# A language-model tower on one core: producers one block further ahead in two stages, and a changed first half of the attention search with a rearranged attention prologue

**Trace summary.** One profiled execution on the slowest core, in us unless ns is written; L12 is line 12 of the kernel. 1 busy time (PEld: TensorE's weight loads), 2 busy tenths in 40 slices (PEclk: granted clock), 3 DMA queues, 4 the chain that ended last, 5 costly groups with the idle time before them and its releaser, 6 DMA issues. The chain is left out here.

```text
span 1778.2 us, 27163 instructions
## 1 busy us (share of the span) xinstructions
PE 1239.0 (70%) x10371; PEld 912.9 (51%) x10371; DVE 1090.6 (61%) x2362; ACT 707.7 (40%) x1109; POOL 420.8 (24%) x412
## 2 busy tenths in 40 slices
PE   4789355867769586785867847799688232777774
PEld 2566244645546455463655524467466221666664
DVE  3543565877777777777687754443477757655531
ACT  3444333454534445343454412444565440223221
POOL 7700000000000000000000000750232701588887
PEclk9989756888968779787787857899777555898898
DMA  5400000000000000000000000000011302233332
GB/s 78 52 1 1 6 1 1 1 1 1 1 2 1 1 1 1 2 1 1 1 1 1 2 1 1 12 0 0 9 36 42 98 10 55 40 56 61 60 56 35
DMA packets 52348, 32.62 MB, mean 18 GB/s; under 512 B 15616, under 2 KB 48384, under 8 KB 52224
## 3 DMA queue, kind: packets, MB, share of 16 engines
q0 software_dynamic: 16128, 15.02, 6.7%
q1 hardware_dynamic: 36096, 15.89, 3.3%
HBM read 17.00 MB, written 13.89 MB: 17 GB/s over the span
## 5 line engine op out<-in xcount | busy, mean ns | idle before, releaser
L1205 POOL CAST at_cp<-at_cn 128x128 f32<-128x128 bf16 x64 | 16.8, 296 | 962.7 <-DVE at_cn L740 760.1
L747 DVE TENSOR_TENSOR at_ee<-ps,at_ee 128x1024 f32<-128x1024 f32 x128 | 150.8, 1219 | 66.6 <-PE ps L946 64.6
L1103 ACT ACTIVATE at_ee<-ps 128x2048 f32<-128x2048 f32 x64 | 120.1, 1877 | 76.4 <-PE ps L899 76.1
L1953 ACT ACTIVATE ex_ht<-ps,ex_bs 128x256 f32<-128x256 f32 x160 | 66.8, 470 | 204.6 <-PE ps L1904 198.8
L1782 POOL DMA_INDIRECT out_dram<-ex_yw,gather_i x80 | 127.9, 1599 | 39.6 <-issue 22.2
L946 PE MATMUL ps<-at_wm,at_ctm 32*128 32x256 f32 x1024 | 108.5, 434 | 30.4 <-DVE at_wm L760 17.1
L899 PE MATMUL ps<-at_qf,at_kf 32*128 32x256 f32 x1024 | 88.7, 466 | 41.1 <-ACT at_ee L1103 26.1
L1767 POOL DMA_INDIRECT ex_xg<-expert_rows,gather_i x80 | 80.2, 1002 | 99.7 <-DVE gather_i L1817 75.6
L920 PE MATMUL ps<-at_ee,at_cp 128*32 128x256 f32 x1024 | 98.5, 550 | 5.2 <-ACT at_mt L1127 5.2
L946 PEld LDWEIGHTS ps<-at_wm,at_ctm 32*128 32x128 f32 x1024 | 71.6, 204 | 58.2 <-DVE at_ee L747 27.1
L674 DVE TENSOR_REDUCE at_hi<-ps 128x64 f32<-128x2048 f32 x32 | 73.3, 2291 | 42.3 <-PE ps L863 42.3
(11 more groups left out here) (295 smaller groups left out, 2828.1 us busy)
## 6 DMA issues: line engine op xcount, KB each, us to landing
out_dram<-x SPq DMA_DIRECT2D x16, 256.0 KB, 2.3
expert_rows<-ro_xh SPq DMA_DIRECT2D x16, 256.0 KB, 2.4
ex_we<-in_ew_dram SPq DMA_DIRECT2D x16, 256.0 KB, 3.5
ex_xg<-expert_rows,gather_i POOLq DMA_INDIRECT x80, 2.5
out_dram<-ex_yw,gather_i POOLq DMA_INDIRECT x80, 3.3
x<-in_emb_dram,f_ids POOLq DMA_INDIRECT x64, 3.7
f_w<-in_W_dram SPq DMA_DIRECT2D x4, 256.0 KB, 3.2
const<-in_consts_dram SPq DMA_DIRECT2D x1, 567.5 KB, 3.8
```

The source lines that it names most:

```text
L747: nc.vector.tensor_tensor(e2, ps[:, j:j + 2, :].rearrange("p b w -> p (b w)"), e2, ALU.mult)\
L1103: nc.scalar.activation(ee[:, b % 2, t, :, :].rearrange("p h w -> p (h w)"), ps[:, 4:8, :].rearrange("p b w -> p (b w)"), ACT.Exp).then_inc ...
```

**Starting point.**

| what | value |
|---|---|
| median of 3 runs | 1776.26 us (1769.29 to 1785.31) |
| profiled execution, its own time | 1780.27 us |
| its span | 1778.2 us |
| mean granted TensorE clock | 0.802 |
| busy: PE, DVE, ACT, POOL | 1239.0, 1090.6, 707.7, 420.8 us |
| first layer, 100 to 120 us | PE busy 16.49 of 20 us, granted clock 0.91 |
| attention prologue, 260 to 280 us | PE busy 9.14, DVE 8.54, ACT 13.00 of 20 us |
| last search, 1020 to 1040 us | PE busy 0.78, DVE 18.34 of 20 us |
| recurrence, 1340 to 1360 us | PE busy 18.11 of 20 us, granted clock 0.78 |
| one counting pass of the search (L708) | 476 ns mean, x144 |

**Task.**

```python
h = emb[x] + pos
x1, x2 = h, 0
for l in range(2):
    y1 = x1 + lsh_attention(layer_norm(x2), Wqk[l], Wv[l], Wo[l], rots[l])
    y2 = x2 + gelu(layer_norm(y1) @ W1[l] + b1[l]) @ W2[l] + b2[l]
    x1, x2 = y1, y2
h = (x1 + x2) / 2                       # x2 = 0 in layer 0: its attention is one constant row

# lsh_attention, 8 heads of 16, 4 hashes, 64 buckets, 256 positions to a sequence
rot     = einsum(qk, rots)
buckets = argmax(concat([rot, -rot]))
order   = argsort(buckets)              # stable
# attention inside windows of 64 sorted positions, each with the window before it

# recurrence over a sequence, n = normalized h
k, p = split(n_norm @ W_gh)
z = sigmoid(k);  g = where(p >= 0, p + 0.5, sigmoid(p))
state[t] = (1 - z[t]) * state[t-1] + z[t] * g[t]
h = h + state + n

# then 8 experts, top 2 of them for each row, with a capacity, added to h
```

**Patch.** In the first layer VectorE normalizes three blocks ahead, not two, and takes the reciprocal root of a group ahead of the normalization that needs it. In the recurrence TensorE makes the gates two blocks ahead of the states that it turns back, not one; there are three sets of gate tiles, not two, and four turned inputs, not three. In the attention search the rounds of 32, 16 and 8 give way to seven counting passes against the fixed bounds 8, 16, ..., 56, whose counts give low and below at once; the rounds of 4, 2 and 1 stay. In the attention prologue the weights of the projection are loaded first, with a semaphore of their own, group 1 is projected into the banks 0 to 3 right after the first rotation of group 0, and its squares and guards go between the hash steps of group 0; the first mark now waits for that projection, since `hits` and `lt` share memory.

```diff
--- before.py
+++ after.py
@@ -459,14 +459,15 @@
                         root(1)
+                        norm(2)
                         for i in range(NBLK):
-                            if i + 2 < NBLK:
-                                norm(i + 2)
+                            if i % 2 == 1 and i // 2 + 2 < NGR:
+                                root(i // 2 + 2)
+                            if i + 3 < NBLK:
+                                norm(i + 3)
                             residual(i)
                             if i % 2 == 0 and i // 2 + 2 < NGR:
                                 group(i // 2 + 2)
-                            if i % 2 == 1 and i // 2 + 2 < NGR:
-                                root(i // 2 + 2)
...
+                eighth, ok8, part8 = psb("eighth", [P, 7]), psb("ok8", [P, 3, 7]), psb("part8", [P, 3, 7])
...
-                K_HASH, K_SEARCH, K_FRONT = 3, 47, 2
+                K_HASH, K_SEARCH, K_FRONT = 3, 36, 2
...
-                WLOADS = 16 * (1 + 1 + 2 + H)
+                QVLOADS, WLOADS = 16 * 3, 16 * (1 + H)
...
-                        sp.wait_ge(s_zero, 1)
-                        sp.dma_start(wo[:], a["Wo"][1]).then_inc(s_wload, 16)
-                        sp.dma_start(wqv[:, P:2 * P], a["Wv"][1]).then_inc(s_wload, 16)
+                        sp.dma_start(wqv[:, P:2 * P], a["Wv"][1]).then_inc(s_qvload, 16)
                         src = a["Wqk"][1].rearrange("p (j e d) -> p j e d", e=2, d=DH)
                         for e in range(2):
                             sp.dma_start(wqv[:, e * 64:(e + 1) * 64].rearrange("p (j d) -> p j d", d=DH), src[:, :, e, :])\
-                                .then_inc(s_wload, 16)
+                                .then_inc(s_qvload, 16)
+                        sp.dma_start(wo[:], a["Wo"][1]).then_inc(s_wload, 16)
+                        sp.wait_ge(s_zero, 1)
...
                         def mark(g, p, first=False):
                             m = g * GB + p
-                            if not first:
+                            if first:
+                                dve.wait_ge(s_qv, 4)
+                            else:
                                 dve.wait_ge(s_ht, m)
                             nc.vector.tensor_tensor(hits, rot, lo_[:].unsqueeze(2).broadcast_to((P, 2 * XR, NK)),
                                                     ALU.is_equal).then_inc(s_hit, 1)
...
-                            bit = NBUCKET // 2
-                            nc.vector.memset(low, 0.0)
-                            link(nc.vector.memset(below, 0.0))
+                            for k in range(7):
+                                ins = nc.vector.tensor_scalar(flags[:, k % 4, :], rows, 8.0 * (k + 1), None, ALU.is_lt,
+                                                              ALU.add, accum_out=eighth[:, k:k + 1])
+                                if k == 3:
+                                    link(ins)
+                            link(ins)
+                            counts8 = eighth[:].unsqueeze(1).broadcast_to((P, 3, 7))
+                            link(nc.vector.tensor_tensor(ok8[:], counts8, C("ranks").unsqueeze(2).broadcast_to((P, 3, 7)),
+                                                         ALU.is_le))
+                            nc.vector.tensor_reduce(low, ok8[:], AX.X, ALU.add)
+                            link(nc.vector.tensor_tensor(part8[:], ok8[:], counts8, ALU.mult))
+                            nc.vector.tensor_scalar(low, low, 8.0, None, ALU.mult)
+                            link(nc.vector.tensor_reduce(below, part8[:], AX.X, ALU.max))
+                            if 8 in at:
+                                at[8]()
+                            bit = 4
                             while bit >= 1:
                                 if bit in at:
                                     at[bit]()
...
-                        for t in (cp, vp_, q_tm, k_tm):
+                        for t in (q_tm, vp_, k_tm, cp):
...
                         for p in range(GB):
                             extremes(0, p)
                             mark(0, p, first=(p == 0))
-                        search(0, 0, {4: lambda: squares(1), 1: lambda: guards(1)})
+                            if p == 1:
+                                squares(1)
+                            elif p == 2:
+                                guards(1)
+                        search(0, 0, {})
...
-                        def project(g):
+                        def project(g, at=4):
                             for n in range(2):
                                 pe.wait_ge(s_xh, g * 2 + n + 1)
                                 for t in range(4):
-                                    ins = nc.tensor.transpose(ps[:, 4 + n, t * P:(t + 1) * P],
+                                    ins = nc.tensor.transpose(ps[:, at + n, t * P:(t + 1) * P],
                                                               xh[:, (n * 4 + t) * P:(n * 4 + t + 1) * P], ident)
...
+                        pe.wait_ge(s_qvload, QVLOADS)
+                        project(0)
+                        pe.wait_ge(s_zero, 9)
+                        turn_qk(0)
                         pe.wait_ge(s_wload, WLOADS)
-                        pe.wait_ge(s_zero, 9)
-                        project(0)
-                        turn_qk(0)
                         pe.wait_ge(s_qkf, 2)
                         for p in range(GB):
                             if p:
                                 pe.wait_ge(s_hit, p)
                             rotate(0, 0, p)
-                            if p:
+                            if p == 0:
+                                project(1, 0)
+                                pe.wait_ge(s_vp, 4)
+                            else:
                                 turn_hits(0, p - 1, 0)
                                 index(0, p - 1, 0)
                                 pe.wait_ge(s_keys, p)
...
                         pe.wait_ge(s_exp, 1)
                         scores(0, 0, 0, 1)
                         pe.wait_ge(s_exp, 2)
-                        project(1)
                         turn_qk(1)
                         start_group(0, 0, 0, 1, 1)
...
-                        def take_qk(g, v):
+                        def root(g):
                             act.wait_ge(s_n2, g + 1)
                             nc.scalar.activation(nrm[:, 1, :], nrm[:, 0, :], ACT.Sqrt).then_inc(s_nrm, 1)
+
+                        def take_qk(g, v):
...
                         take_qv(0, 0)
+                        root(0)
                         take_qk(0, 0)
+                        front_in(1)
+                        take_qv(1, 1, 0)
                         for p in range(GB):
                             take_hits(0, p, 0)
                             take_keys(0, p, 0)
-                        front_in(1)
+                            if p == 1:
+                                root(1)
                         exps(0, 0, 0)
                         exps(0, 0, 1)
-                        take_qv(1, 1)
                         take_qk(1, 1)
...
-                NL = 3
+                NL, NGATE = 4, 3
...
-                gate = psb("gate", [P, 2, 4, BLK])
+                gate = psb("gate", [P, NGATE, 4, BLK])
...
                         gates(0)
                         turn(1)
+                        gates(1)
+                        turn(2)
                         for i in range(NBLK):
-                            if i + 1 < NBLK:
-                                gates(i + 1)
                             if i + 2 < NBLK:
-                                turn(i + 2)
+                                gates(i + 2)
+                            if i + 3 < NBLK:
+                                turn(i + 3)
                             back(i)
                             logits(i)
...
-                            if i >= 2:
-                                act.wait_ge(s_st, 2 * (i - 1))
+                            if i >= NGATE:
+                                act.wait_ge(s_st, 2 * (i - NGATE + 1))
                             for c, (bank, scale, f, b) in enumerate(((0, 1.0, ACT.Sigmoid, 0), (0, -1.0, ACT.Sigmoid, 2),
                                                                      (1, 1.0, ACT.Sigmoid, 1), (1, 1.0, ACT.Relu, 1))):
-                                nc.scalar.activation(gate[:, i % 2, c, :], ps[:, G0 + 2 * (i % 2) + bank, :], f,
+                                nc.scalar.activation(gate[:, i % NGATE, c, :], ps[:, G0 + 2 * (i % 2) + bank, :], f,
                                                      scale=scale, bias=bias[:, b:b + 1]).then_inc(s_sig, 1)
 
                         act.wait_ge(s_f, 3)
...
                         sigmoids(0)
-                        for i in range(NBLK - 1):
-                            if i + 2 < NBLK:
-                                evac(i + 2)
-                            sigmoids(i + 1)
-                            if i + 4 < NBLK:
```

(31 more changed lines are left out.)

**Forecast.** TensorE was taken to bound the first layer and recurrence, with other limits in attention. Savings of 25 (first layer), 12 (prologue), 2.5 (last search) and 15 us (recurrence) sum to 54 us, giving 1722 us, range 1697 to 1748.

**Outcome.** The kernel now needs 4.7% less time.

The kernel after takes 1692.88 us (median of 4 runs, 1681.25 to 1702.88) against 1773.65 us before: ratio 0.953, 95% interval 0.946 to 0.961. The profiled execution took 1691.38 us against 1780.27 us, its span is 1689.4 us against 1778.2 us.

The account below looks back on a forecast made before the run.

Parts of the forecast that it names:

- the step that failed: Recurrence: gates made two blocks ahead have states ready in time, ending TensorE's 17.8 us wait; 15 us taken as gain.
- a possible extra: Recurrence: a higher granted clock could add to the 15 us taken; no size given.
- First layer: First layer: statistics leave TensorE's path by normalizing a block earlier; six pairs of blocks at 4.2 us, 25 us less.
- the new pair at 16.0 us: First layer: work of two blocks without the stall, 2 x (3.60 + 0.66 + 3.74) us, against 20.25 us.
- Attention prologue: Before attention's first bounds: 10.86 us wait for group 1's squares goes, about 4 us back; with first search, 12 us less.
- the smaller terms: Attention prologue: first search 2.5 us shorter; first mark and second rotation delayed by the projection, about 4 us back.
- Steady search: Attention, six groups: search about 2.5 us shorter, but the saving becomes a longer wait for squares; nothing gained.
- the last search: Attention's end: the last search does give its saving, 2.5 us.
- The feared way to a slower kernel: Whole kernel: waits only move, root delays hidden layer, projection costs over 15 us, recurrence clock falls; about 1785 us, slower 0.03.

**Why the prediction was wrong in size, and right in kind.**

The forecast was 1722 us (1697 to 1748), 54 us less, and the kernel took 1692.88 us, 80.8 us less; its profiled execution, from which the stages below are read, is 88.8 us shorter. Two stages that TensorE bounds gave most of it, the recurrence 33.1 us and the first layer 31.8 us: in both TensorE no longer stands still for another engine, and its same matmuls then run at a higher granted clock. Every stage gained that was forecast to gain; the sum was too small, mostly in one term.

**Recurrence, the step that failed: 15 us were taken for the wait, and the clock, left as a possible extra, was put at nothing.** Before the change TensorE waited 17.8 us for the scanned states, because the gates were made one block ahead of them. The stage went from 131.4 to 98.3 us, 33.1 us less, and the change to the recurrence alone made the kernel 31.4 us faster (ratio 0.980 to 0.986). The idle part of that was as forecast: TensorE's idle time fell by 14.4 us, from 28.0 to 13.7 us, of which 9.1 us are one wait for a weight at the start of the stage, in both kernels. The rest, 18.7 us, is TensorE's own work, 103.4 us at a granted clock of 0.75 before and 84.6 us at 0.85 after. The trace of before held most of this price: a record of the 128x512 gate matmuls took 833 ns in the recurrence, and one of the same shape 617 ns in the first layer, which ran at a clock of 0.94. For the 64 records of the gates that is 13.8 us, an estimate from these two rows. The clock was low because TensorE stood still again and again: with one needless matmul put into the wait of each block the clock rose to 0.84 and the stage, with 16.7 us more to do, took 121.6 us in place of 131.4. So the wait had two prices, and the second was the larger.

**What lay behind the wait was missed as well.** VectorE's scan of 128x256 took 1069 ns in the mean before, since GpSimd's passes over 128x512 ran beside it; with these cut to one column of 128 it took 678 ns, the clock rose to 0.84 and the kernel became 17.3 us faster. The wait for states stayed at 15.6 us in that kernel, so the order of TensorE's work causes the wait, and GpSimd made single waits longer (2.17 us in place of 1.38 us where the timelines were read). TensorE's idle time in the stage was 25.9 us there, nearly the 28.0 us of before, so its total alone does not set the clock; whether the length of the single waits does, no run shows by itself. The change leaves GpSimd's interference in place, but off TensorE's path: VectorE's first operation on the gates now takes 1007 ns, against 683 ns before, and TensorE still waits only 1.4 us for the states that come of it. The Trainium skill says in SBUF — State Buffer, under "SBUF: two separate sides", that a VectorE instruction with two SBUF inputs and a GpSimd instruction that reads SBUF use one shared port pair, which one of them holds at a time. The traces agree that such pairs slow down: two scans took 1.27 us alone, and 2.07 or 2.79 us beside GpSimd.

**First layer: right cause, 25 us forecast, 31.8 us measured.** Six times TensorE waited for the normalized block; these waits went, and two blocks fell from 20.25 to 14.89 us. Six such pairs make 32 us. Of the stage's 31.8 us, 20.9 us are idle time and 10.9 us are TensorE's own work, at a clock of 1.00 in place of 0.94: here the forecast had the clock's price in it without naming it, since it took both blocks of a pair at 3.74 us for the multiplication by W2, which behind a wait had taken up to 5.37 us. It fell short because it set the new pair at 16.0 us by adding three durations for a block, 3.60, 0.66 and 3.74 us. From start to start the three take 0.44, 3.57 and 3.44 us, some 7.44 us for a block, since in the rows one begins before the one ahead of it has ended. In the trace of before these starts stood at 98.12, 98.56 and 102.13 us, and at 114.93 and 118.37 us for the last.

**Attention prologue: 12 us forecast, 16.2 us measured.** The 10.86 us wait for the squares of group 1 is gone. The first mark of hash hits, which the forecast saw delayed by about 4 us together with the second rotation, waits 3.07 us for the inserted projection. The first bounds came 94.3 us after the first layer, in place of 110.5 us; the prologue alone, with the old search, made it 96.3 us and the kernel 16.1 us faster. Which of the smaller terms was too low is not traced.

**Steady search: forecast to gain nothing in six groups, as it turned out.** The fixed bounds made VectorE ready earlier for squares that come from the projection, and its wait for them grew from 2.1 to 2.3 us to 4.33 us in each of six groups. The search alone gave 6.7 us in all, with the last search 3.3 us shorter (2.5 us forecast), and not 8 times its saving. In the first search, with the old prologue, the wait grew as well, from 10.86 to 14.61 us. The 5.8 us that the whole change shows from the first to the last bounds are, past those 3.3 us, not traced to a cause.

The feared way to a slower kernel, the square root of ScalarE holding up the first layer, did not come: where the timeline was read the root ended at 62.88 us, and the hidden layer that needs the evacuation behind it began at 64.04 us, right behind the matmuls ahead of it.

**What to carry to other kernels.**

In a stage that TensorE bounds at a low granted clock, a wait of TensorE can have two prices: its own time, and the difference of the same matmuls' durations between this stage and one at a higher clock, which the trace of before shows. Making the producers one block further ahead paid in two stages where the engine that waited was the one that bounds the stage; where the saved work lay ahead of another wait, as in the search, only that wait grew. To price a chain of matmuls, subtract their starts, and don't add their durations.

**What the runs showed of the hardware.**

- Two VectorE scans of 128x256 took 1.27 us alone, and 2.07 or 2.79 us beside GpSimd's 128x512 passes.
- The clock rose with little less idle time: with GpSimd's passes cut TensorE was idle for 25.9 us of the recurrence, against 28.0 us before, in shorter single waits (1.24 to 1.82 us against 1.44 to 2.18 us past the first), and the granted clock was 0.84 against 0.75.
- A counting pass over 128x256 bf16 took 416 ns against a constant bound, and 476 ns against a bound for each partition read from SBUF.
